# Cross-attention phase with the first query projection ahead of the output product, merged key products, and normalisation sums moved to the feed-forward phase

**Profile.** One profiled execution on the slowest core, in us unless ns is written; L12 is line 12 of the kernel. 1 busy time (PEld: TensorE's weight loads), 2 busy tenths in 40 slices (PEclk: granted clock), 3 DMA queues, 4 the chain that ended last, 5 costly groups with the idle time before them and its releaser, 6 DMA issues. The chain is left out here.

```text
span 1072.1 us, 24878 instructions
## 1 busy us (share of the span) xinstructions
PE 1027.7 (96%) x8928; PEld 794.4 (74%) x8928; DVE 680.1 (63%) x1369; ACT 553.6 (52%) x1151; POOL 415.8 (39%) x412
## 2 busy tenths in 40 slices
PE   6999999999968799999999999998899999999996
PEld 6888888898747577777777777776677777777774
DVE  4565466546657588888888888889443543544433
ACT  5433443344346477777777777774333434334332
POOL 3423342234244455555555555553222223222221
PEclk9999999999998899999999999999899999999999
DMA  8311211121114512221122211210000000000001
GB/s 250 70 36 40 59 39 39 39 59 33 36 31 137 167 50 57 53 56 49 49 49 49 49 49 49 49 29 1 1 1 21 0 20 20 20 0 20 20 1 40
DMA packets 47679, 49.19 MB, mean 46 GB/s; under 512 B 21793, under 2 KB 31777, under 8 KB 47649
## 3 DMA queue, kind: packets, MB, share of 16 engines
q1 hardware_dynamic: 47648, 48.78, 17.3%
HBM read 31.99 MB, written 4.19 MB: 34 GB/s over the span
## 5 line engine op out<-in xcount | busy, mean ns | idle before, releaser
L780 POOL TENSOR_TENSOR e<-e,q_inv 128x512 f32<-128x512 f32 x128 | 131.0, 1045 | 83.8 <-DVE q_inv L944 81.5
L1326 POOL TENSOR_TENSOR h_lo<-h,h_hi 128x256 f16<-128x256 f32 x112 | 75.1, 671 | 222.4 <-ACT h_hi L1359 221.6
L1447 DVE TENSOR_TENSOR h<-ps_c,gate 128x256 f32<-128x256 f32 x112 | 47.1, 421 | 160.7 <-ACT gate L1355 160.6
L1355 ACT ACTIVATE gate<-ps_c 128x256 f32<-128x256 f32 x112 | 43.0, 384 | 190.7 <-PE ps_c L1520 190.6
L237 POOL TENSOR_TENSOR prob<-prob,neg_max 128x512 f32<-128x512 f32 x64 | 65.5, 1044 | 194.2 <-DVE neg_max L412 194.2
L1134 PEld LDWEIGHTS ps_b<-ident,e 128*128 128x128 f32 x1024 | 120.8, 142 | 21.4 <-POOL e L780 1.7
L1134 PE MATMUL ps_b<-ident,e 128*128 128x128 f32 x1024 | 134.0, 274 | 1.3 <-POOL e L780 1.3
L1520 PE MATMUL ps_c<-x2T_hi,wg 128*128 128x256 f16 x448 | 104.7, 274 | 3.3 <-DVEq L1389 3.3
L1520 PE MATMUL ps_c<-x2T_lo,wg 128*128 128x256 f16 x448 | 104.7, 274 | 0.0
L1520 PE MATMUL ps_c<-x2T_lo,wu 128*128 128x256 f16 x448 | 104.6, 274 | 0.0
L1520 PE MATMUL ps_c<-x2T_hi,wu 128*128 128x256 f16 x448 | 104.6, 274 | 0.0
(11 more groups left out here) (174 smaller groups left out, 2397.3 us busy)
## 6 DMA issues: line engine op xcount, KB each, us to landing
c_raw<-in_ctx SPq DMA_DIRECT2D x32, 256.0 KB, 3.8
x_raw<-y SPq DMA_DIRECT2D x64, 128.0 KB, 2.3
xb<-in_x SPq DMA_DIRECT2D x8, 512.0 KB, 3.6
k_diag<-kT SPq DMA_DIRECT2D x64, 64.0 KB, 2.4
ctxT<-in_ctxT SPq DMA_DIRECT2D x32, 128.0 KB, 2.3
out<-result SPq DMA_DIRECT2D x8, 512.0 KB, 2.8
xT<-in_xT SPq DMA_DIRECT2D x7, 512.0 KB, 3.4
wg<-in_wgT SPq DMA_DIRECT2D x1, 1792.0 KB, 8.5
```

The lines of the kernel that those rows point to most:

```text
L780: pool.tensor_tensor(es, es, q_inv[:, n, b, :].unsqueeze(2).broadcast_to([P, XH, HW]), ALU.mult)\
L1326: pool.tensor_tensor(h_lo[:, f, :], h[:, f % 2, :], h_hi[:, f, :], ALU.subtract).then_inc(h_ready, 1)
```

**Old kernel.**

- time, median of 3 runs: 1075.38 us (1072.93 to 1075.71)
- profiled execution, its own time: 1073.88 us
- its span: 1072.1 us
- TensorE matmul busy: 1027.7 us (96%)
- TensorE weight load busy: 794.4 us (74%)
- VectorE busy: 680.1 us (63%)
- ScalarE busy: 553.6 us (52%)
- GpSimd busy: 415.8 us (39%)
- mean granted TensorE clock: 0.988
- window 404 to 764 us (360 us): PE, DVE, ACT, POOL busy: 352.24, 305.10, 251.50, 182.95 us

**Reference program.**

```python
# cross-attention: q = x, k = v = ctx, (32, 64, 512); 8 heads of 64
qh = softmax(Wq q, over the 64 rows of a head) * 64 ** -0.5
kh = softmax(Wk k, over the 512 columns)
context = einsum('bhdn,bhen->bhde', kh, Wv k)
out = Wo einsum('bhde,bhdn->bhen', context, qh) + bo
norm = maximum(sqrt(sum(out * out, over the 64 rows)), 1e-12)
x = layernorm(x + out / norm * g * sqrt(64))
# feed-forward: hidden size 1792
x = layernorm(x + (silu(x Wg) * (x Wu)) Wd)
```

**Modification.** In the cross-attention loop the first query projection goes ahead of the output product of the previous pair. The four key products per pair become one call with two passes, one over three tiles and one over the fourth, which needs four key buffers where there were two. Three query tiles of four are shifted by VectorE, one by TensorE; before it was two and two. ScalarE rounds the next pair's rows at the end of an iteration and copies the output later. The sums of squares leave the loop. Only those of the first two pairs are still made in this phase, after the loop; for the next two pairs squares, sums and roots are made after the loop as well, and for all others in the feed-forward phase, two tiles ahead. There a product with a block matrix of ones sums and spreads in one step; ScalarE takes the root of the whole tile, GpSimd bounds it, VectorE inverts it in quarters. The steps of the layer norm move to later places in the feed-forward loop.

```diff
-        square = sb("square", [P, D])
+        square = sb("square", [P, 2, D])
         half_ones = sb("half_ones", [P, 2])
+        batch_ones = sb("batch_ones", [P, P])
...
-        vector_shifts, tensor_shifts = [0, 2], [1, 3]
+        vector_shifts, tensor_shifts = [0, 1, 2], [3]
...
-                    if not first:
-                        squares(i - 1)
+                    if last:
+                        first_squares()
                     if not last:
-                        if not first:
-                            pool.wait_ge(sq_ready, i)
                         split_ctx(i + 1)
                         pool.wait_ge(c_ready, i + 2)
...
+                def first_squares():
+                    pool.wait_ge(y_ready, 3)
+                    pool.tensor_tensor(square[:, :, :], out_y[:, 0:2, :], out_y[:, 0:2, :], ALU.mult)\
+                        .then_inc(sq_ready, 1)
...
+                pool.wait_ge(y_ready, 5)
+                for p in range(2):
+                    pool.tensor_tensor(norm.sq[p][:, :], out_y[:, 2 + p, :], out_y[:, 2 + p, :], ALU.mult)\
+                        .then_inc(norm.sq_ready, 1)
+                for p in range(2):
+                    pool.wait_ge(norm.sqhi_ready, p + 3)
+                    pool.tensor_tensor(norm.sq_lo[p][:, :], norm.sq[p][:, :], norm.sq_hi[:, p, :].bitcast(F32),
+                                       ALU.subtract).then_inc(norm.sqlo_ready, 1)
+                for p in range(2):
+                    pool.wait_ge(norm.norm_ready, p + 3)
+                    pool.tensor_scalar(norm.inv_wide[:, p, :], norm.inv_wide[:, p, :], 1e-12, None, ALU.max)\
+                        .then_inc(norm.floor_ready, 1)
...
-                    act.wait_ge(x_in, 64 * i + 64)
-                    act.activation(x_split[:, :, :], x_raw[:, :, :], ACT.Copy).then_inc(x_rounded, 1)
+                    if first:
+                        split_x(0)
                     exp_k(i, 2)
                     exp_k(i, 3)
-                    if not first:
-                        copy_y(i - 1)
-                    copy_k(i, 1)
                     if not last:
                         split_ctx(i + 1)
                     exp_q(i, 0)
+                    copy_k(i, 1)
+                    if not first:
+                        copy_y(i - 1)
                     copy_k(i, 2)
                     exp_q(i, 1)
                     copy_k(i, 3)
                     exp_q(i, 2)
+                    if not last:
+                        act.wait_ge(p_done, 16 * i + 16)
+                        split_x(i + 1)
                     copy_q(i, 0)
...
+                act.wait_ge(norm.ones_ready, 3)
+                act.activation(norm.ones_r[:, :], batch_ones[:, :], ACT.Copy).then_inc(norm.ones_rounded, 1)
...
-                act.activation(r_norm[:, :], sumsq[:, 0:2 * 2 * DC], ACT.Sqrt).then_inc(r_norm_ready, 1)
+                act.wait_ge(p_done, 16 * PAIRS)
+                act.wait_ge(r_sums_ready, 1)
+                act.activation(r_norm[:, :], r_sums[:, :], ACT.Sqrt).then_inc(r_norm_ready, 1)
+                copy_q(PAIRS - 1, 3)
+                for p in range(2):
+                    act.wait_ge(norm.sq_ready, p + 3)
+                    act.activation(norm.sq_hi[:, p, :], norm.sq[p][:, :], ACT.Copy).then_inc(norm.sqhi_ready, 1)
+                for p in range(2):
+                    act.wait_ge(norm.sums_done, p + 3)
+                    act.activation(norm.inv_wide[:, p, :], t_bank(p), ACT.Sqrt).then_inc(norm.norm_ready, 1)
...
                     for b in range(2):
                         dve.wait_ge(p_done, 16 * i + 8 + 2 * n + b + 1)
                         top = q_maxv[:, b, :] if n in vector_shifts else q_max[:, b, :]
-                        dve.tensor_reduce(top, proj_bank(n, b).rearrange("p (h d) -> p h d", d=HW),
-                                          AX.X, ALU.max, negate=True).then_inc(qmax_done, 1)
-                    if n in vector_shifts:
-                        for b in range(2):
+                        rows = proj_bank(n, b).rearrange("p (h d) -> p h d", d=HW)
+                        dve.tensor_reduce(top, rows, AX.X, ALU.max, negate=True).then_inc(qmax_done, 1)
+                        if n in vector_shifts:
                             dve.wait_ge(qmax_done, 8 * i + 2 * n + b + 1)
-                            dve.tensor_tensor(e[:, n, b, :].rearrange("p (h d) -> p h d", d=HW),
-                                              proj_bank(n, b).rearrange("p (h d) -> p h d", d=HW),
-                                              q_maxv[:, b, :].unsqueeze(2).broadcast_to([P, XH, HW]), ALU.add)\
+                            dve.tensor_tensor(e[:, n, b, :].rearrange("p (h d) -> p h d", d=HW), rows,
+                                              top.unsqueeze(2).broadcast_to([P, XH, HW]), ALU.add)\
                                .then_inc(vshift_done, 1)
                 def sum_q(i, n):
...
+                def first_rows_sums():
+                    dve.wait_ge(sumsq_done, 1)
+                    dve.tensor_scalar(r_sums[:, :], ps[:, 0, 0:2 * 2 * DC], 1e-24, None, ALU.max)\
+                       .then_inc(r_sums_ready, 1)
...
                     sum_q(i, 1)
                     max_q(i, 3)
                     sum_q(i, 2)
-                    if not first:
-                        copy_sumsq(i - 1)
...
                 copy_q(PAIRS - 1, 2)
                 fold_sums(PAIRS - 1)
                 first_rows_norms()
...
-                def keys_ctx(i, j):
-                    for b in range(2):
-                        pe.wait_ge(tcopy_done[b], 8 * i + j + 2)
-                    if j == 0:
-                        pe.wait_ge(ctxT_in, 32 * i + 32)
-                    for n in range(DC):
+                def keys_ctx(i):
+                    pe.wait_ge(ctxT_in, 32 * i + 32)
+                    for first_j, end_j in ((0, DC - 1), (DC - 1, DC)):
                         for b in range(2):
-                            ins = pe.matmul(G[HW * b:HW * b + HW, P * j:P * j + P], ctxT[:, n, b, :], kT[:, j % 2, b, n, :],
-                                            start=(n == 0), stop=(n == DC - 1))
+                            pe.wait_ge(tcopy_done[b], 8 * i + end_j + 1)
+                        for n in range(DC):
+                            for b in range(2):
+                                ins = pe.matmul(G[HW * b:HW * b + HW, P * first_j:P * end_j]
+                                                .rearrange("p (j k) -> p j k", k=P),
+                                                ctxT[:, n, b, :], kT[:, first_j:end_j, b, n, :],
+                                                start=(n == 0), stop=(n == DC - 1))
                     ins.then_inc(g_done, 1)
...
+                def first_sums():
+                    pe.wait_ge(sq_ready, 1)
+                    pe.wait_ge(exp_done, 16 * PAIRS + 2)
+                    for p in range(2):
+                        for n in range(DC):
+                            k = 2 * DC * p + 2 * n
+                            ins = pe.matmul(ps[:, 0, k:k + 2], square[:, p, P * n:P * n + P], half_ones[:, :],
+                                            start=True, stop=True)
                     ins.then_inc(sumsq_done, 1)
...
...
                         transpose_q(i - 1, 3)
                     project_k(i, 3)
                     transpose_k(i, 0)
+                    project_q(i, 0)
                     if not first:
                         output(i - 1)
-                    project_q(i, 0)
                     transpose_k(i, 1)
-                    keys_ctx(i, 0)
                     project_q(i, 1)
                     shift_q(i, 0)
                     transpose_k(i, 2)
-                    keys_ctx(i, 1)
                     project_q(i, 2)
                     shift_q(i, 1)
                     transpose_k(i, 3)
-                    keys_ctx(i, 2)
-                    if not first:
-                        sum_squares(i - 1)
                     project_q(i, 3)
                     shift_q(i, 2)
+                    keys_ctx(i)
                     transpose_q(i, 0)
-                    keys_ctx(i, 3)
...
                 shift_q(PAIRS - 1, 3)
                 transpose_q(PAIRS - 1, 1)
+                first_sums()
                 transpose_q(PAIRS - 1, 2)
                 mix(PAIRS - 1)
...
+                pe.wait_ge(norm.ones_rounded, 1)
+                for p in range(2):
+                    pe.wait_ge(norm.sqlo_ready, p + 3)
+                    pe.wait_ge(tcopy_done[p], 8 * PAIRS + 1)
+                    for r, part in enumerate((norm.sq_hi[:, p, :], norm.sq_lo[p][:, :])):
+                        ins = pe.matmul(t_bank(p), norm.ones_r[:, :], part, start=(r == 0), stop=(r == 1))
+                    ins.then_inc(norm.sums_done, 1)
...
-                sum_squares(PAIRS - 1)
...
             @block.gpsimd
             def _(pool):
-                def widen(t):
-                    pool.wait_ge(norm_done, 2 * t + 1)
```

(164 more changed lines are left out.)

47 lines of the change are left out of this document (15 added, 32 removed).

**Outcome.** The kernel now needs 0.7% more time.

The changed kernel takes 1083.14 us (median; 1078.74 to 1086.69) against 1075.18 us before: ratio 1.007, 95% interval 1.0051 to 1.009. It is slower by 0.7%, where 1% faster was forecast.

A forecast was written before the change was run, and what follows sets the result against it. TensorE was taken to set the 26.0 us cross-attention lap, VectorE second; afterwards VectorE and the output product together give 25.3 us. Fifteen laps at 0.7 us save about 10 us, for 1065 us, range 1053 to 1074 us.

The forecast's parts named there:

- TensorE set the pace before, with VectorE second: Cross-attention loop: TensorE busy throughout the 26.0 us lap; VectorE idle 2.62 us per lap awaiting the first query projection.
- What the change takes off TensorE: Cross-attention lap: sums of squares 1.05 us, one shift pair 0.60 us, merged key products 0.4 us; TensorE alone near 24.2 us.
- the shift pair: Cross-attention lap: one of two shift pairs leaves TensorE, saving at most 0.60 us.
- Its upper bounds: TensorE's cross-attention lap: at most 1.05 us for sums of squares and 0.60 us for a shift pair, since busy times overlap.
- The merging of the key products: Cross-attention lap on TensorE: merging three of the four key products removes weight loads, put at 0.4 us.
- the idle time moves to the second query tile: Cross-attention lap: output product and a transpose precede the second query tile, leaving VectorE 1.3 us idle.
- VectorE's work, and with it the lap: Cross-attention loop: VectorE's work about 24.0 us per lap, plus 1.3 us idle, giving a lap of 25.3 us.
- The price of the moved shift: Cross-attention lap on VectorE: a shift pair costs 1.28 us, about 1.2 us net of the dropped copy of sums.
- Hand-over and feed-forward phase: Hand-over: zero, give or take 2 us; feed-forward: 14 transposed-norm blocks go, 12 product pairs come, each at most 0.60 us.
- VectorE's reciprocals: Feed-forward phase: the new reciprocals, like the squares and roots, lie on engines with room there.
- TensorE's new pairs of products: Feed-forward phase: 12 pairs of 512-column products come, priced like the removed transposed blocks, 0.60 us each at most.
- The strongest way to slower: Cross-attention: VectorE falls behind at each shift, transposes wait for its sums; lap 26.4 us, 1082 us; chance of slower 0.07.

**Why the prediction was wrong.**

The forecast was 1065 us, 1% faster; the kernel takes 1083.14 us against 1075.18 us before. A lap is one pair's turn through the cross-attention loop.

**What decided it.** The kernel became slower because the shift of one more query tile moved to VectorE, together with a new order in which each shift comes right behind its own maximum. With the whole change but that tile's shift left on TensorE the kernel takes 1057.06 us, 1.8% faster than before (ratio 0.9818, 0.9781 to 0.9856) instead of 0.7% slower. With the tile on VectorE and only the old order of maxima and shifts put back, it takes 1070.81 us (ratio 0.9945). The two together, put into the kernel before without the rest, cost 1.7% (1094.29 us).

**That TensorE set the pace before, with VectorE second: half right.** TensorE was busy throughout, but the two were nearly tied. A loop runs from a maximum on VectorE through the exponential and TensorE's projections and output product to the query maxima, and from there through VectorE's own chain back. Cut at the second query tile's maximum, its legs were 10.58 us (the last 3.03 us of them VectorE's work on the first query tile) and 15.42 us. When a third tile and the new order were given to VectorE in the kernel before, the lap grew at once, from 26.0 to 27.3 us, although VectorE still idled 2.54 us per lap. Idle time that ends with a late product in such a loop is no room for work that comes behind that product.

**What the change takes off TensorE: right.** With the one shift put back on TensorE the lap is 24.68 us, with TensorE busy 99% of the loop. The forecast had 24.2 us for TensorE with that shift gone, and the shift pair at up to 0.60 us. (Its upper bounds as they stand would give 23.95 us; from start to start, the sums of squares were 0.91 us and the shift pair 0.45 us, which give the 24.2.) The merging of the key products was put at 0.4 us without a row to show it: the new call takes 3.61 us from its start to the next product's, where each of the four separate ones took 1.02 to 1.03 us, so it gave about 0.5 us.

**That the idle time moves to the second query tile: right in place, and in size partly by luck.** VectorE waits 0.89 us there and 0.3 us at a key tile; 1.3 us was forecast. But VectorE's normalisation of a row block, which lies just ahead of that wait, took 1.23 us instead of 0.50 us, and so filled some 0.7 us that would have been wait.

**The step that failed: VectorE's work, and with it the lap.** The forecast had 24.0 us of work and a lap of 25.3 us. Measured, the lap is 26.14 us and the work is the lap less the two waits, 26.14 - 1.20 = 24.9 us. The price of the moved shift was not the error. It costs 1.46 us of the lap (14.97 to 16.43 us on VectorE's leg); 0.26 us of that is its order, and the other 1.20 us are what the forecast had. What had no price is the order. The diff changes two maxima, two shifts to maximum, shift, maximum, shift. Each shift then needs the result of the operation just in front of it: it starts 519.97 - 519.25 = 0.72 us after its maximum, while independent ones follow each other at about 0.60 us. That is 0.26 us per tile, and 0.51 us per lap for the two tiles behind the wait: with the old order restored and three tiles still on VectorE the lap fell to 25.63 us. The lap missed by 0.84 us, or 12.6 us in fifteen laps; the order is 7.7 us of them. The other 0.33 us per lap lie in the estimates of VectorE's work and idle time, which no run takes apart.

**The term that was missing: the clock.** The lap of 26.14 us alone explains only about 2 us of the 8 us by which the kernel is slower. TensorE now waits 1.70 us per lap in front of a query transpose. In two of twelve steady laps of the profiled execution the granted clock fell to the lower level after that wait, and those took 27.2 us, 2.2 us more between them. With useless products put into the wait (0.77 us of it left) the lap stayed at 26.14 us, no lap was slow, and the time fell from 1083.14 to 1077.62 us. So some 5 us go with TensorE's idle time, by the difference of the two medians; the traces show 2 us of it, in the two slow laps. That in the slowest timed executions more laps fell is argued from their lower mean clock (0.971 and 0.972 beside 0.977 in the profiled one), not seen in a trace. What makes the clock fall in one lap and not in another stays open. The Trainium skill, Perfetto Trace Analysis, section Matmul Optimizations, puts the general rule so: "The matmul engine dynamically scales power based on utilization, so it's important that matmuls execute back-to-back in batches." The run with useless products agrees: more products, closer together, took less time. Another run shows that it isn't that simple: with the first query projection back behind the output product, TensorE waited 1.36 and 1.71 us in each lap and no steady lap was slow.

**Hand-over and feed-forward phase: within the forecast, in part by luck.** For the hand-over the forecast had zero, give or take 2 us, and it took 1.8 us more; but it took 19.1 us too with VectorE's part of the change alone, so these 1.8 us can't be put down to the new work there. The feed-forward phase took 1.5 us less. VectorE's reciprocals of 0.92 us each found room, while TensorE's new pairs of products, priced at 0.60 us or less like the transposed blocks, were 0.47 and 0.39 us each.

**The strongest way to slower was the right one, and its number was luck.** It had VectorE falling behind and the transposes waiting for it, a lap of 26.4 us and 1082 us. The lap was 26.14 us, and the clock, which that sum leaves out, made up most of the rest. TensorE waits there for a copy by VectorE out of a PSUM bank, which comes late because VectorE is behind, and not for its sums. This way had been given too small a chance, since the net of the lap was taken from an estimate of VectorE's work and not from the starts of the operations that lie on the loop.

**What to carry to other kernels.**

Before work is moved to an engine with idle time, find out what ends that idle time. If it is a product at the end of a chain that the engine itself starts, the idle time is part of a loop. Work placed ahead of the wait fills it: VectorE's normalisation grew by 0.7 us there and cost nothing. Work placed behind it lengthens the lap. Price a moved operation by starts and not by busy time, and look at whether it reads what the operation in front of it writes; the order of four operations was worth 12 us here, some 8 us of them by the lap alone. When a step is taken off the busiest engine and the time doesn't fall, check both what it waits for now and whether its clock still holds.

**What the runs showed of the hardware.**

TensorE's clock fell after waits that recur in every lap, but not in every lap: 2 of 12 steady ones in the profiled execution, each costing 27.22 - 26.13 = 1.09 us; with 0.77 us instead of 1.70 us of wait, none did. How busy TensorE was just before doesn't tell the laps apart. It was busy 2.29 us of the 4 us from 454 us on, and the clock fell; it was busy 2.30 us of the 4 us from 428 us on, around the same wait, and the clock stayed up. With the first query projection behind the output product it was busy 2.37 us of the 4 us from 467 us on, and in that kernel none of twelve steady laps was slow.

VectorE's normalisation of one row block took 0.50 us before and 1.23 us after. After the change it starts while GpSimd splits the context (a 2.37 us operation from 520.58 us on) and ends 0.3 us behind it. By the Trainium skill, SBUF — State Buffer, section SBUF: two separate sides, VectorE and GpSimd share one pair of ports, and when a VectorE operation needs that pair (in a mode that uses two ports, or with two inputs in SBUF), whichever of the two engines starts first holds it for its whole instruction. The rows fit that. With the first query projection behind the output product the normalisation starts at 524.01 us, after GpSimd's operation has ended (519.95 us and 2.37 us long), and takes 0.50 us again; no run changes this overlap alone. It cost nothing, since VectorE waited 0.89 us behind it anyway.
